# One program of steps: attention, ffn and projections beside the scan, experts' tiles behind the last unit

## The diff under test

All stages after setup become one stage. A counter G of steps runs from -204 to 1,848, and every engine's program is generated by one loop over G: at each G first the scan step (for G from 0 to 1,023), then the routing of the span before, the projections, the norms, ffn and attention pieces, and the expert tiles that fall on that G. A unit of attention starts every 16 steps and lasts 32, the first at -188; the ffn and the projections of four units follow 80 steps behind the first of them. The tiles of all spans form one row, which starts at step 868 with a new tile every 5 steps; the splitting of the experts' weights runs in pieces from step -204. Some operations change engine or shape: the splitting goes to ScalarE and GpSimd, the latent scores are computed only over the latents that the span can see, and the routed rows of each span have DRAM buffers of their own. All loops of the hardware disappear.

```diff
-T0 = 52
 STRIDE = 5
-KP = 23
+LINKS = 6
...
+F0 = -188
+G0 = F0 - 16
+TS0 = 868
+TILES = NJ * NT
+GE = TS0 + STRIDE * TILES + 60
...
+def units_at(G):
+    return [(u, G - F0 - 16 * u) for u in range(NU) if 0 <= G - F0 - 16 * u <= 31]
+def halves_at(G):
+    return [(q, G - F0 - 64 * q - 80) for q in range(2 * NJ) if 0 <= G - F0 - 64 * q - 80 <= 34]
+def firsts_at(G):
+    return [(j, G - F0 - P * j) for j in range(NJ) if -15 <= G - F0 - P * j <= -3]
+def tiles_at(G):
+    return [(g, G - TS0 - STRIDE * g) for g in range(TILES) if -14 <= G - TS0 - STRIDE * g <= 11]
+def results_at(G):
+    return [(p, G - TS0 - STRIDE * (NT * p + NT - 1) - 17) for p in range(NJ)
+            if 0 <= G - TS0 - STRIDE * (NT * p + NT - 1) - 17 <= 40]
...
         @block.tensor
+            def unit(u, k):
...
+                elif k in (13, 15):
+                    r = 0 if k == 13 else 1
+                    if r:
+                        e.wait_ge(s_ptd, u + 1)
+                    else:
+                        e.wait_ge(s_exp, 2 * u + 2)
+                        wait(e, s_gr, u)
+                    for b in range(NB):
+                        last = e.transpose(b6[:, P * b:P * b + P], Pr[:, b, 2 * r:2 * r + 2, :].rearrange("p g k -> p (g k)"), m.ident[:, :])
+                    last.then_inc(s_t, 1)
+                    if r:
+                        e.wait_ge(s_vx, u + 1)
+                        weighted(u, 0)
...
+            for G in range(G0, GE):
+                r, s = divmod(G, P)
+                if 0 <= r < NJ:
+                    step(G)
+                if 0 <= r - 1 < NJ:
+                    ending(r - 1, s)
+                for j, h, n in drives_at(G):
+                    drive(j, h, n)
+                for j, k in firsts_at(G):
+                    first_norm(j, k)
+                for q, k in halves_at(G):
+                    half(q, k)
+                for u, k in units_at(G):
+                    unit(u, k)
+                for i, k in tiles_at(G):
+                    tile(i, k)
...
         @block.gpsimd
+            def result(p, k):
+                if k < 2 * B:
+                    b, v = divmod(k, 2)
+                    if k == 0:
+                        for n in range(2):
+                            e.wait_ge(s_res[n], 16 * len(range(n, NT * (p + 1), 2)))
+                        wait(e, s_yd, 4 * p)
+                    e.indirect_dma_start(yg[:, b, v, :], None, m.ys[p][:, :],
+                                         bass.IndirectOffsetOnAxis(slu[:, p, B * v + b:B * v + b + 1], 0)).then_inc(s_got[b // 2], 16)
...
-STAGES = (setup, norm_all, local_attention, latent_attention, ffn, scan_and_experts)
+STAGES = (setup, wave)
```

More of the change, by code:

```diff
@@ L137, in lay_out @@
     m.rstd4 = sb("rstd4", [P, B])[:, :]
[L138 to L143, removed]
+    m.gvx = sb("gvx", [P, B, LH, 9])
+    m.vhm = sb("vhm", [P, LH, 8])
+    m.hm8 = sb("hm8", [P, LH])
+    m.lmask = sb("lmask", [P, 8 * LH])
     m.psum = ctx.enter_context(nc.psum_tensor("psum", [P, 8 * 512], F32))
@@ L359, in moments @@
     assert n[0] == MOMENTS
-def norm_all(nc, ctx, m, a):
-    def sem(name):
[L366 to L467, removed]
@@ new lines, in firsts_at, with splits_at, drives_at @@
+def firsts_at(G):
[5 more added lines that the diff above has]
+            if 0 <= G - TS0 - STRIDE * (NT * p + NT - 1) - 17 <= 40]
+def splits_at(G):
+    return [(c, G - G0 - 8 * c) for c in range(SPLITS) if 0 <= G - G0 - 8 * c <= 9]
+def drives_at(G):
+    r, s = divmod(G, P)
+    out = []
+    if 0 <= r < NJ and s % 2 == 1 and 3 <= s <= 17:
+        out.append((r, 1, (s - 3) // 2))
+    if 0 <= r + 1 < NJ and (113 <= s <= 116 or 120 <= s <= 123):
+        out.append((r + 1, 0, s - 113 if s <= 116 else s - 116))
+    return out
@@ L1116, in scan_and_experts @@
     s_cm, s_yd, s_out = sem("first_added"), sem("combined"), sem("written")
+    w = B * P
     c = Cut(m.work)
-    w = B * P
+    xn = [c.take(N5).rearrange("p (b d) -> p b d", b=HALF) for _ in range(2)]
+    pool = c.take(B * 8).rearrange("p (b n) -> p b n", b=B)
+    poolx = c.take(B * 64).rearrange("p (b n h) -> p b n h", b=B, h=LH)
+    gkf = c.take(B * 64).rearrange("p (b n) -> p b n", b=B)
+    gkh, gkl = [c.take(B * LH * NL, F16).rearrange("p (b n) -> p b n", b=B) for _ in range(2)]
+    gvh, gvl = [c.take(B * 4 * 72, F16).rearrange("p (b k c) -> p b k c", b=B, k=4) for _ in range(2)]
@@ new lines, in wave @@
+    rec = c.take(H)
+    glr = c.take(2 * 2 * H).rearrange("p (v s) -> p v s", v=2)
+    gq = c.take(P, F16)
+    Sl, Pl = c.take(LH * NL), c.take(LH * NL)
+    Ph, lPT = c.take(2 * LH * NL, F16), c.take(2 * LH * NL, F16)
+    mxl, lrec = c.take(LH), c.take(LH)
+    mixb, latf, latT, rem, fin, finT = [c.take(D) for _ in range(6)]
+    lat = latf[:, 0:LD].rearrange("p (h d) -> p h d", h=LH)
+    front = c.at
+    t = Cut(m.work)
+    wt = [t.take(6 * DFF, F16).rearrange("p (n f) -> p n f", n=6) for _ in range(6)]
@@ new lines, in wave @@
+    xt = [t.take(2 * D, F16) for _ in range(4)]
+    xT = [t.take(2 * P, F16) for _ in range(2)]
+    sa, hb = t.take(N5), t.take(N5)
+    hh, hl = t.take(N5, F16), t.take(N5, F16)
+    yo = [t.take(D) for _ in range(2)]
+    yg = t.take(2 * w).rearrange("p (b k d) -> p b k d", b=B, k=2)
+    assert t.at <= front, (t.at, front)
+    xb, qb, qT, y1, y2 = [c.take(N5, BF16) for _ in range(5)]
+    ft, fs, fq = [c.take(N5) for _ in range(3)]
+    ring = [m.work[:, c.at + 2 * N5 * n:c.at + 2 * N5 * (n + 1)] for n in range(RING)]
@@ L1136, in scan_and_experts @@
+    inpN, gN, CN = [c.take(w) for _ in range(3)]
+    inpV, gV, CV = [v.rearrange("p (b t) -> p b t", b=B) for v in (inpN, gN, CN)]
+    n3 = c.take(N5).rearrange("p (b d) -> p b d", b=HALF)
+    x3, tmp, gT = [c.take(N5) for _ in range(3)]
     lg = c.take(B * E).rearrange("p (b e) -> p b e", b=B)
@@ L1139, in scan_and_experts @@
     ixf = c.take(B * 2).rearrange("p (b e) -> p b e", b=B)
-    ws, wsK = [c.take(B * 2).rearrange("p (b e) -> p b e", b=B) for _ in range(2)]
+    ws = c.take(NJ * B * 2).rearrange("p (j b e) -> p j b e", j=NJ, b=B)
     eqk = c.take(2 * B * E).rearrange("p (k b e) -> p k b e", k=2, b=B)
@@ L1204, in drive, with first_norm @@
-            def drive(q, h, n):
+            def first_norm(j, k):
+                if k in (-13, -11):
+                    h = 0 if k == -13 else 1
+                    e.wait_ge(s_xn, 2 * j + h + 1)
+                    if h:
+                        e.wait_ge(s_cp, 2 * j + 1)
+                    else:
+                        wait(e, s_g, 2 * j - 1)
+                    for b in range(HALF):
+                        last = e.transpose(bZ[:, P * b:P * b + P], xn[h][:, b, :], m.ident[:, :])
+                    last.then_inc(s_tr, 1)
+                elif k == -8:
+                    e.wait_ge(s_pool, j + 1)
+                    e.wait_ge(s_cp, 2 * j + 2)
+                    e.matmul(bZ[:, 0:B * 8], m.wgk[:, :], pool.rearrange("p b n -> p (b n)"), start=True, stop=True).then_inc(s_lat1, 1)
+                elif k == -6:
+                    e.wait_ge(s_spread, 4 * j + 1)
+                    e.wait_ge(s_tail, min(2 * j + 2, 2 * NJ - 1))
+                    at = 64 * (j % 2)
+                    for b in range(B):
+                        last = e.matmul(bZ[at:at + 64, LD * b:LD * b + LD],
+                                        poolx[:, b, :, :].rearrange("p n h -> p (n h)"), m.wgv[:, :], start=True, stop=True)
+                    last.then_inc(s_lat1, 1)
@@ new lines, in scores @@
+            def scores(u, n):
+                if n:
+                    e.wait_ge(s_sm, 2 * u + 1)
+                else:
+                    e.wait_ge(s_qx, u + 1)
+                    wait(e, s_sm, 2 * u)
+                for i in range(2):
+                    b = 2 * n + i
+                    last = e.matmul(b5[:, HG * KW * i:HG * KW * (i + 1)], qx[:, b, :, :].rearrange("p h q -> p (h q)"),
+                                    kx[:, :, WIN * b:WIN * b + KW], start=True, stop=True)
+                last.then_inc(s_sc, 1)
@@ new lines, in tile @@
+                    wait(e, s_ye, i)
+                    p, at = divmod(i, NT)
+                    e.matmul(bY[:, 0:D], oh[:, p, at:at + 1].broadcast_to([P, P]), m.b3s[:, :], start=True, stop=False)
+                    for ch in range(NC4):
+                        f = slice(P * ch, P * ch + P)
+                        e.matmul(bY[:, 0:D], hh[:, f], W[:, 4, f], start=False, stop=False)
+                        e.matmul(bY[:, 0:D], hh[:, f], W[:, 5, f], start=False, stop=False)
+                elif k == 9:
+                    e.wait_ge(s_hl, i + 1)
+                    for ch in range(NC4):
+                        f = slice(P * ch, P * ch + P)
+                        last = e.matmul(bY[:, 0:D], hl[:, f], W[:, 4, f], start=False, stop=ch == NC4 - 1)
+                    last.then_inc(s_dn, 1)
@@ L1440, in expert, with split, first_norm @@
-            def expert(p, i, k):
```

(247 more changed lines are left out.)

1572 lines of the change are left out of this document (582 added, 990 removed).

## The computation

```python
x = x + attn0(ln(x))    # 16 heads of 8: causal window of 32 keys, gated; plus 8 heads on 64 pooled latents
                        # (token t sees latents 0 .. t//16), gated; then @ w_out
x = x + ffn0(ln(x))     # x_q, k_q rounded to float8_e4m3; y = x_q @ k_q * scales + bias
x = x + attn1(ln(x))    # inp = xn @ W_in.T + b_in; gate = sigmoid(inp @ W_gate.T + b_gate); u = inp @ B.T
                        # for t in 1024 steps: s = gate_t * tanh(s @ A.T + u_t) + (1 - gate_t) * inp_t
                        # out = states @ W_out.T + b_out
x = x + ffn1(ln(x))     # router: top 2 of 8 experts, weights softmax of the two logits
                        # expert: (silu(x @ W1 + b1) * (x @ W2 + b2)) @ W3 + b3,  128 -> 512 -> 128
```

## Where the time went without the edit

| | |
|---|---|
| median of 3 runs | 2352.91 us (2351.22 to 2355.42) |
| the profiled execution's own time | 2353.37 us |
| its span | 2351.6 us |
| TensorE busy | 1729.8 us (74%) |
| VectorE busy | 1280.7 us (54%) |
| ScalarE busy | 961.1 us (41%) |
| GpSimd busy | 971.3 us (41%) |
| mean granted TensorE clock | 0.817 of full speed |
| HBM read, written | 176.64 MB, 55.05 MB |

### Profiler output for the unedited kernel

The page is one execution under the profiler, slowest core; times in us unless marked ns, Lnnn a source line. Parts: engine busy times, 40 slices in busy tenths (PEclk is TensorE's granted clock), DMA queues, the critical chain, the costliest instruction groups (busy, mean ns, idle before and its releaser), DMA issues. The chain is left out here.

```text
span 2351.6 us, 54387 instructions
## 1 busy us (share of the span) xinstructions
PE 1729.8 (74%) x20026; PEld 1496.6 (64%) x20026; DVE 1280.7 (54%) x3679; ACT 961.1 (41%) x3009; POOL 971.3 (41%) x1017
## 2 busy tenths in 40 slices
PE   1588888888886111666799797897997988969574
PEld 1477777776664000555688686786886877868463
DVE  6766666666996994112346354454454544544442
ACT  0455555556885211111253343343433433425232
POOL 3243433435897543110423615417236154162443
PEclk9699999998998555555597797896977969979887
DMA  3000000000002315500253553643625436437373
GB/s 89 1 2 0 0 0 0 0 0 2 1 0 72 107 36 194 217 0 0 105 189 96 186 161 112 196 145 117 224 84 187 158 106 202 145 119 239 121 257 111
DMA packets 132673, 234.10 MB, mean 100 GB/s; under 512 B 15904, under 2 KB 90992, under 8 KB 132496
## 3 DMA queue, kind: packets, MB, share of 16 engines
q0 software_dynamic: 34688, 161.51, 20.4%
q1 hardware_dynamic: 93920, 69.23, 9.3%
q10 hardware_dynamic: 3888, 1.00, 0.2%
HBM read 176.64 MB, written 55.05 MB: 99 GB/s over the span
## 5 line engine op out<-in xcount | busy, mean ns | idle before, releaser
L1235 PE MATMUL psum<-work,w5T 128*128 128x8 f32 x2048 | 454.1, 294 | 173.7 <-DVE work L1595 171.2
L1235 PEld LDWEIGHTS psum<-work,w5T 128*128 128x128 f32 x2048 | 390.0, 237 | 257.2 <-DVE work L1595 240.6
L1595 DVE TENSOR_TENSOR work<-psum,work 128x8 f32<-128x8 f32 x1024 | 174.9, 171 | 636.8 <-ACT psum L1399 628.9
L1399 ACT ACTIVATE psum<-psum 128x8 f32<-128x8 f32 x1024 | 166.3, 162 | 698.9 <-PE psum L1235 695.2
L1294 PE MATMUL psum<-work,xnT 128*128 128x128 f16 x1472 | 346.5, 235 | 0.0
L1295 PE MATMUL psum<-work,xnT 128*128 128x128 f16 x1472 | 346.4, 235 | 0.0
L1296 PE MATMUL psum<-work,xnT 128*128 128x128 f16 x1472 | 346.4, 235 | 0.0
L1293 PE MATMUL psum<-work,bst 128*128 128x128 f16 x1472 | 343.3, 233 | 0.5 <-ACT work L1419 0.5
L1541 POOL DMA_INDIRECT xnT<-wd,work x184 | 175.6, 954 | 354.3 <-PE psum L1317 331.6
L537 POOL TENSOR_TENSOR work<-work 128x512 f32<-128x512 f32 x128 | 133.4, 1042 | 196.2 <-DVE work L658 196.2
L1521 POOL DMA_INDIRECT xs<-work x128 | 130.8, 1022 | 170.3 <-DVE work L1686 134.4
(11 more groups left out here) (275 smaller groups left out, 4164.5 us busy)
## 6 DMA issues: line engine op xcount, KB each, us to landing
xs<-mix SPq DMA_DIRECT2D x1, 11776.0 KB, 33.0
ys<-mix SPq DMA_DIRECT2D x1, 11776.0 KB, 64.8
work<-xs SPq DMA_DIRECT2D x184, 64.0 KB
ys<-work SPq DMA_DIRECT2D x184, 64.0 KB
X<-in_x SPq DMA_DIRECT2D x8, 512.0 KB, 8.8
mix<-in_W SPq DMA_DIRECT2D x2, 2048.0 KB, 8.7
wd<-xnT SPq DMA_DIRECT2D x4, 1024.0 KB, 9.1
out<-X SPq DMA_DIRECT2D x8, 512.0 KB
```

What stands on the lines that cost most here:

```text
L1235: e.matmul(U[:, B * t:B * t + B], AT, R[:, :, before:before + 1].rearrange("p b o -> p (b o)"), start=False, stop=True, skip_group_check=T ...
L1399: e.activation(u, u, ACT.Tanh).then_inc(s_th, 1)
L1595: e.tensor_tensor(R[:, :, t:t + 1].rearrange("p b o -> p (b o)"), U[:, B * t:B * t + B], g[:, :, t:t + 1].rearrange("p b o -> p (b o)"), A ...
```

## Measured

New time over old: 1.0577, so slower.

The kernel with the change takes 2490.44 us (median of 4 runs, 2484.39 to 2494.58), the kernel before 2354.16 us on the same chip. The ratio is 1.0577, with a 95% interval of 1.0550 to 1.0604: 136 us slower. The profiled execution has a span of 2490.0 us, with TensorE 1983.0 us busy (80%) and a mean granted clock of 0.758, against 0.817 before.

What follows compares the result with a forecast made beforehand. Engine work in program order around one scan chain was to set the pace beside attention. Setup 60, units ahead 130, steps beside attention 1,300, scan with tiles 190, tiles 530 and end 40 made 2,250 us, between 2,070 and 2,440.

Steps and rivals of the forecast that it cites:

- the start: Up to the first scan step: setup about 60 us, then 204 steps ahead of the scan, about 130 us.
- the steps beside attention: 868 scan steps running beside attention, estimated at 1.5 us each, 1,300 us.
- the tiles alone: The 153 expert tiles left after the scan, at 3.45 us each with some gather stalls, 530 us.
- the rest: Stretches outside the three named: scan with tiles, 190 us, and the last gathers and stores, 40 us.
- the twelve units ahead of the scan: Attention units in the 204 steps before the scan, at 10 to 11 us each, about 130 us.
- Scan with tiles: 156 steps with scan and expert tiles together, at 1.2 us each, 190 us.
- the tail: The last gathers and stores at the end of the kernel, 40 us.
- break-even: Time of a step beside attention at which the change gains nothing: near 1.62 us.
- the low clock: Beside attention, TensorE's granted clock stays near 0.50: one reason for 1.75 us a step; slower overall had 0.30.
- bursts of attention's products: Beside attention, attention matmuls lie before the scan's next product: other reason for 1.75 us a step; slower overall 0.30.
- the strongest way to a slower end: A step beside attention takes 1.75 us, not 1.5: 217 us more, 2,470 us; slower overall had 0.30.

## Afterwards

### Why the forecast had the wrong direction

The main cause of the slower time is TensorE's granted clock in the stretch where attention runs beside the scan. There TensorE is busy for 1033 of 1,200 us, and its clock is 0.67, a mix of the levels 1.2 and 2.4 GHz, where windowed attention had 0.99 in its own stage. With six products that nobody reads put into seven of every 16 steps the clock rose to 0.83 and the kernel took 2364 us instead of 2490. With the gathers of the tiles' results spread out as well it took 2270 us, and with twelve such products in place of six the clock rose to 0.93 and it took 2241 us. Steps that get shorter when TensorE is given more work and a higher clock are steps for which TensorE's speed sets the pace. The second cause is those gathers: spread out alone they gave 97 us. Either remedy alone leaves the kernel 0.3% and 1.5% slower than the kernel before; together (2270 us, with six products) they make it 3.6% faster.

The Trainium skill, page "TensorE: Matmul & The Clock Gate", section "Part 1: The HAM clock gate", says of this clock: "the default state is throttled, and activity releases the throttle." The trace agrees in the direction: adding products raised the clock from 0.67 to 0.83 and 0.93. It also shows that the busy share of a profile does not tell the clock: 86% busy went with 0.99 in the old stage and with 0.67 in the new one.

The forecast added up 2,250 us, 240 less than measured: 83 us too little for the start, 97 for the steps beside attention and 88 for the tiles alone, less 28 that the rest took under its forecast. Point by point:

- The forecast took TensorE's time for a unit of attention (128 positions of one sequence) from the old stages, where the clock was 0.99 and 0.78, added 16 scan products, came to 1.1 us a step and allowed 1.5, an allowance for which it gave no working. Measured were 1.60. This step failed by the clock: TensorE was busy for 1.38 us of each step (86% of 1.60), and the same scores product took 537 ns instead of 391. With twelve additional products, at a clock of 0.93, a step took 1.45 us, and without those products' own busy time TensorE was busy for some 0.93 us of it ((1084 - 315) of 1,200 us). So the sum would have served for a TensorE that keeps its clock. VectorE, put at about 1.0 us a step, measured 0.83 (624 of 1,200 us); the old stages' rows would have given about 0.7, but nothing rested on it.
- The start was put at 190 us and took 273. The forecast gave the twelve units ahead of the scan 10 to 11 us each, as the old stages had; the clock in the start was 0.70 to 0.75. Six additional products shortened this stretch by 27 us. With twelve the clock was 0.99 there and the first scan step still came at 249 us, so the other 56 us or so are not the clock alone. What makes them was not tried.
- The tiles alone were put at 3.45 us each, 3.2 for an undisturbed one and some stalls for the gathers. The undisturbed tile measured 3.23 us; the stalls were mis-sized: the mean is 4.04 us, 88 us more in all. GpSimd takes 1.25 us from the start of one gather to the next, and a step of the tiles 0.65 us (3.23 us over 5 steps). So 16 gathers at one a step make GpSimd late with the weight loads that stand among them, and VectorE's additions of the gathered rows wait in front of the tiles' products. With only the additions moved later the kernel gained 35 us and TensorE waited for weights instead; with one gather every four steps, and the additions behind them, it gained 97 us and a tile took 3.49 us.
- Scan with tiles (190 forecast, 170 measured) and the tail (40 and 32) came out near the forecast.
- The forecast put its break-even at 1.62 us a step, so the measured 1.60 alone would not have turned the direction: the start and the tiles had to fail too. It named the low clock and bursts of attention's products in front of the scan's product as the strongest way to a slower end, at 1.75 us a step and 2,470 us. That 2,470 lies close to the measured 2490 is in part luck, since the step was 1.60 and the start and the tiles made up the difference. Of the two reasons it gave, the clock is shown. The bursts were not shown to matter: with the value products moved to emptier steps the kernel took 2484 us, and its interval overlaps that of the change. The sum took the clock of the old attention stage for that of the same work mixed with scan steps.

The Trainium skill, page "DMA: Bandwidth & Descriptors", section "SWDGE vs HWDGE vs iDMA", says that DMAs issued from GpSimd, indirect ones among them, have their descriptors made by software on GpSimd. The trace has GpSimd occupied for 0.94 us by an indirect gather, with 0.30 us between two; it does not show what GpSimd does in that time.

What stays open: why attention's products beside the scan, and already those of the twelve units ahead of it, get a lower clock than the same work in the old stage. The runs show that more products raise it, not which property of the old order kept it up.

### What to carry to other kernels

Before work is moved under a chain that leaves TensorE short gaps, take its TensorE time at the lower clock as one case of the sum: here the same product took 537 ns instead of 391 in the mean at the same busy share. When TensorE sets the pace at a low granted clock, a few products that nobody reads in its light steps are a quick test, and here they were also a remedy. Indirect DMAs that come in a row belong spread over the time that they serve, so that the loads behind them in the same engine's order still come early.

### What the runs showed of the hardware that was not expected

TensorE got faster by being given more: 42 additional bf16 products of 128 columns for every unit shortened the kernel by 126 us, and 42 more by a further 29 (the gathers spread in both). Their own time was not free, 199 us of busy time between 300 and 1,500 us with six at a place and 315 us with twelve, and the stretch still became shorter.
